# Attention: a batch's choice of experts in nine steps and its statistics in four, between the maxima

### What does this kernel compute?

```python
x = x + ga * _L1_attn_ref(h, ...)      # 16 heads of 8; softmax over 1024 keys
h = _layernorm(x, axis=-1) * (1 + cb) + sb
logits = jnp.einsum('bsd,de->bse', x, Wg)              # 8 experts
P = jax.nn.softmax(logits, axis=-1)
_, topk_idx = jax.lax.top_k(P, 2)
P_topk = P * mask
P_norm = P_topk / (P_topk.sum(axis=-1, keepdims=True) + EPS)
# ... each token's two experts, summed by P_norm
```

### What was edited?

The eight tiles' statistics of a batch (`stats`, one call behind the eighth maximum) become four calls of two tiles each, behind the third to the sixth maximum. The twenty operations of the choice (`choose`, one call behind the eighth maximum) become nine calls of two or three (step 8 of four) operations: two behind the last two maxima of the unit's first loop, seven behind the first seven of its second loop. The operations are the same, but that the first choice is struck out into `r.place` instead of `p`.

```diff
+def dve_best(k, chain, r, i, step):
+    nc, tiles = k.nc, r.tiles
+    p, cand, masks, values, best = (r.scr[n] for n in ("p", "cand", "masks", "values", "r"))
+    rank = k.rank[:].unsqueeze(1).broadcast_to([P, tiles, E])
+    left = p if i == 0 else r.place[:, 0]
+    if step == 0:
+        chain.link(nc.vector.tensor_reduce(values[:, i, :], left[:], AX_X, ALU.max))
+        chain.link(nc.vector.tensor_tensor(cand[:], left[:], wide(values[:, i, :]), ALU.is_equal))
+    elif step == 1:
+        chain.link(nc.vector.tensor_tensor(cand[:], cand[:], rank, ALU.mult))
+        chain.link(nc.vector.tensor_reduce(best[:], cand[:], AX_X, ALU.max))
+    else:
+        chain.link(nc.vector.tensor_tensor(masks[:, i], wide(best[:]), rank, ALU.is_equal))
+        if i == 0:
+            chain.link(nc.vector.scalar_tensor_tensor(out=r.place[:, 0], in0=masks[:, i], scalar=-4.0, in1=p[:], op0=ALU.mult, op1=ALU.add))
...
+                def stats_of(j, i):
+                    tile0 = span(j)[0] + 2 * i
+                    if i == 0:
+                        dve.wait_ge(s_chosen, count(DVE_CHOICES, j, "residual"))
+                        if 0 < j:
+                            dve.wait_ge(s_scaled, count(POOL_SCALES, j - 1, "norm"))
+                    for t in range(2):
+                        chain_r.add(nc.vector.bn_stats(k.bstats[:, t, :], k.X[:, tile0 + t, :]))
+                    chain_r.wait()
+                    for t in range(2):
+                        chain_r.add(nc.vector.bn_aggr(k.MV[:, tile0 + t, :], k.bstats[:, t, :]))
+                    chain_r.wait()
+                    if i == TB // 2 - 1:
+                        all_tiles = slice(span(j)[0], span(j)[0] + TB)
+                        nc.vector.tensor_scalar(whole.spread[:], k.MV[:, all_tiles, 1], LN_EPS, None, ALU.add).then_inc(s_chosen, 1)
+
+                def choose_step(j, i):
+                    if i == 0:
+                        dve.wait_ge(s_taken, count(ACT_TAKES, j, "soft"))
+                        dve_probabilities(k, chain_r, whole)   # 3 operations
+                    elif i < 7:
+                        dve_best(k, chain_r, whole, (i - 1) // 3, (i - 1) % 3)
+                    elif i == 7:
+                        dve_pick(k, dve, chain_r, whole, before, j, s_chosen)
+                    else:
+                        dve_shares(k, chain_r, whole, 1e-9)   # 4 operations
...
                             if u == LAST + 5 and n == 13:
                                 stats(B - 1)
+                            if b >= 0 and at == 4 and n >= TOPS - 2:
+                                choose_step(b, n - (TOPS - 2))
                         best(u + 1)
...
                         if b >= 0 and at == 1 and n == 1:
                             residual(b)
-                    if b >= 0 and at == 1:
-                        stats(b)
+                        if b >= 0 and at == 1 and 2 <= n < 2 + TB // 2:
+                            stats_of(b, n - 2)
+                        if b >= 0 and at == 4 and n < 7:
+                            choose_step(b, n + 2)
                     if b >= 0 and at == 3:
                         shift(b)
-                    if b >= 0 and at == 4:
-                        choose(b)
```

More of the change, by code:

```diff
@@ L1250, in dve_stats, with wide, dve_probabilities, dve_shares @@
     k.nc.vector.tensor_scalar(r.spread[:], k.MV[:, tile0:tile0 + r.tiles, 1], LN_EPS, None, ALU.add).then_inc(done, 1)
+def dve_best(k, chain, r, i, step):
+    nc, tiles = k.nc, r.tiles
+    p, cand, masks, values, best = (r.scr[n] for n in ("p", "cand", "masks", "values", "r"))
+    def wide(v):
+        return v.unsqueeze(2).broadcast_to([P, tiles, E])
+    rank = k.rank[:].unsqueeze(1).broadcast_to([P, tiles, E])
[10 more added lines that the diff above has]
+            chain.link(nc.vector.scalar_tensor_tensor(out=r.place[:, 0], in0=masks[:, i], scalar=-4.0, in1=p[:], op0=ALU.mult, op1=ALU.add))
+def dve_probabilities(k, chain, r):
+    nc, p, v = k.nc, r.scr["p"], r.scr["values"][:, 0, :]
+    chain.link(nc.vector.tensor_reduce(v, p[:], AX_X, ALU.add))
+    chain.link(nc.vector.reciprocal(v, v))
+    chain.link(nc.vector.tensor_tensor(p[:], p[:], v.unsqueeze(2).broadcast_to([P, r.tiles, E]), ALU.mult))
+def dve_shares(k, chain, r, guard):
+    nc, values, inv = k.nc, r.scr["values"], r.scr["r"]
+    chain.link(nc.vector.tensor_tensor(inv[:], values[:, 0, :], values[:, 1, :], ALU.add))
+    chain.link(nc.vector.tensor_scalar(inv[:], inv[:], guard, None, ALU.add))
+    chain.link(nc.vector.reciprocal(inv[:], inv[:]))
+    chain.link(nc.vector.tensor_tensor(values[:], values[:], inv[:].unsqueeze(1).broadcast_to([P, 2, r.tiles]), ALU.mult))
 def dve_pick(k, dve, chain, r, before, j, done):
```

### What did one profiled run look like?

How to read it: one execution, slowest core, us unless ns; L and a number is a source line. 1 busy time by engine, 2 the same in 40 slices (tenths; PEclk the granted TensorE clock), 3 DMA queues, 4 the chain that set the end, 5 groups by cost and what they waited for, 6 DMA issues and landing times. The chain is left out here.

```text
span 1326.6 us, 23493 instructions
## 1 busy us (share of the span) xinstructions
PE 1113.7 (84%) x8588; PEld 549.6 (41%) x8588; DVE 1058.1 (80%) x1700; ACT 890.8 (67%) x1624; POOL 457.7 (35%) x626
## 2 busy tenths in 40 slices
PE   4865599996849999999989989989999896979990
PEld 3642377775512333333323323323323232758870
DVE  7687676776789999989899988999888972766763
ACT  5432344443717889887878887878878684858870
POOL 1013165555701231312206013043023184276662
PEclk9898799999858999999989998989989897989995
DMA  6993000000381233121002000111000014568745
GB/s 235 409 408 151 0 2 0 0 0 7 113 317 41 81 113 103 67 104 26 12 16 91 26 11 16 50 48 44 25 2 2 1 59 160 210 218 279 271 164 190
DMA packets 51100, 135.12 MB, mean 102 GB/s; under 512 B 9946, under 2 KB 16242, under 8 KB 46896
## 3 DMA queue, kind: packets, MB, share of 16 engines
q1 hardware_dynamic: 31648, 74.81, 16.4%
q10 hardware_dynamic: 13328, 46.15, 8.9%
q0 software_dynamic: 6016, 12.74, 2.7%
HBM read 62.87 MB, written 72.25 MB: 102 GB/s over the span
## 5 line engine op out<-in xcount | busy, mean ns | idle before, releaser
L1771 DVE TENSOR_REDUCE halfmax<-p_m 128x2 f32<-128x1024 f32 x512 | 601.1, 1219 | 53.0 <-PE p_m L1601 47.7
L1756 ACT ACTIVATE prob<-p_s 128x512 f32<-128x512 f32 x1024 | 551.8, 595 | 115.2 <-PE p_s L1617 95.1
L1628 PE MATMUL p_out<-prob,Vs 128*32 128x256 f32 x4096 | 335.9, 400 | 23.7 <-ACT xn L1717 16.1
L1601 PE MATMUL p_m<-K,Q 48*128 48x512 bf16 x1024 | 210.2, 408 | 42.1 <-DVE halfmax L1771 31.1
L1617 PE MATMUL p_s<-Q,K 51*128 51x512 bf16 x1024 | 214.2, 390 | 1.0 <-DMA Q<-mrows 0.7
L1628 PEld LDWEIGHTS p_out<-prob,Vs 128*32 128x32 f32 x4096 | 82.2, 109 | 203.9 <-issue 119.9
L1601 PEld LDWEIGHTS p_m<-K,Q 48*128 48x128 bf16 x1024 | 49.8, 93 | 246.8 <-issue 136.4
L907 POOL TENSOR_TENSOR mid_parts<-hT,mid_parts 128x512 fp32r<-128x512 f32 x64 | 84.4, 1319 | 91.4 <-ACT mid_parts L832 91.3
L2074 POOL DMA_INDIRECT results<-scaled,index x92 | 95.2, 1035 | 42.0 <-issue 25.0
L1617 PEld LDWEIGHTS p_s<-Q,K 51*128 51x128 bf16 x1024 | 84.1, 95 | 41.6 <-ACT prob L1756 21.2
L1477 POOL TENSOR_TENSOR mparts<-top,ones 128x16 bf16<-128x16 f32 x32 | 7.7, 242 | 258.2 <-DVE top L1777 235.8
(11 more groups left out here) (420 smaller groups left out, 1792.7 us busy)
## 6 DMA issues: line engine op xcount, KB each, us to landing
slot_rows<-fill ACTq DMA_DIRECT2D x1, 33800.0 KB, 88.4
w_ring<-packed_weights SPq DMA_DIRECT2D x23, 1026.5 KB, 5.3
got<-slot_rows SPq DMA_DIRECT2D x23, 520.0 KB, 5.9
packed_weights<-parcel SPq DMA_DIRECT2D x8, 1024.0 KB, 5.0
Q<-q_parts SPq DMA_DIRECT2D x64, 96.0 KB
K<-k_parts SPq DMA_DIRECT2D x64, 96.0 KB
parcel<-in_L_ffn_W SPq DMA_DIRECT2D x16, 256.0 KB, 5.2
X<-in_L_attn_x ACTq DMA_DIRECT2D x4, 512.0 KB, 6.9
```

The source lines that it names most:

```text
L1601: last = nc.tensor.matmul(pair_of(("top", u, n))[:, par * GN:(par + 1) * GN], Q[rows_of, q, pair, at:at + P], K[rows_of, q, pair, kh * GN: ...
L1628: last = nc.tensor.matmul(p_out[32 * h:32 * h + 32, part * HQ:(part + 1) * HQ], Vs[:, quad(u) % 2, kt, h, :], prob[:, kt % 2, h, part * HQ ...
L1756: nc.scalar.activation(prob[:, kt % 2, h, :], score_tile(4 * kt + h)[:, :], ACT.Exp).then_inc(s_exp, 1)
L1771: nc.vector.tensor_reduce(halfmax[:, u % 2, n, :], pair_of(("top", u, n))[:, :].rearrange("p (a s) -> p a s", a=2), AX_X, ALU.max).then_in ...
```

### How long did it take before?

| | before |
|---|---|
| time, median of 3 | 1330.85 us (1327.39 to 1331.08) |
| the profiled execution: time | 1328.47 us |
| the profiled execution: span | 1326.6 us |
| mean granted TensorE clock | 0.926 |
| PE busy | 1113.7 us (84%) |
| DVE busy | 1058.1 us (80%) |
| ACT busy | 890.8 us (67%) |
| POOL busy | 457.7 us (35%) |

### What was expected?

The prediction took DVE to set the pace in the second attention, 97% busy. Of 11.7 us that DVE lost around the bursts in three batches it took two thirds, 8 us: 1330.85 less 8 gives 1323 us, range 1314 to 1331.

### Did it help?

Change in run time: -0.35%.

| | before | after |
|---|---|---|
| time, median of 20 | 1329.74 us (1324.41 to 1332.04) | 1324.28 us (1315.84 to 1334.69) |
| ratio, 95% interval | | 0.9965 (0.9949 to 0.9982) |
| profiled execution: time | 1328.47 us | 1319.51 us |
| profiled execution: span | 1326.6 us | 1317.7 us |
| mean granted TensorE clock | 0.926 | 0.939 |

The kernel became faster by 0.35%, 4.7 us of 1329.74 by the ratio, with an interval from 0.18 to 0.51%; the medians are 5.5 us apart. Executions of one kernel differ with their mean granted clock: of the changed kernel's twenty, the five shortest took 1315.84 to 1319.76 us at 0.937 to 0.939, and the three longest 1331.27 to 1334.69 us at 0.921. The two profiled executions are 8.9 us apart. To see which part of that is the change's, both spans are cut where the first exponential of unit 0 and the last one of unit 31 stand.

The account below looks back on a forecast made before the run.

Parts of the forecast that it names:

- The low clock as what a burst leaves behind: Second attention: after a burst stops PE, the granted clock is 0.50 and DVE is busy only 1.24 of 2.00 us.
- pauses of under a microsecond: With two to four short operations behind each maximum, PE was to pause for less than a microsecond at a time.
- Its term for the choice: DVE's lost time in the windows behind the choice, 1.8 and 1.7 us, which the change could remove.
- the sum of 11.7 us: DVE's lost time behind choice and statistics, about 3.9 us for a batch and 11.7 us for three.
- The cut by a third: Only two thirds of 11.7 us taken, 8 us: the residual's operation still holds PE up and other waits remain.
- "DVE sets the pace": Second attention: DVE is busy 22.22 of 23.00 us, 97%, in an undisturbed unit's window at clock 1.00.
- The long stop itself: First choice: PE waits 4.1 us in one piece for a free buffer of the maxima; expected to go.
- The statistics' term: DVE's lost time in the windows behind the statistics, 1.5 and 2.8 us, which the change could remove.
- strongest way to be slower: Statistics right behind the residual, ten more PE stops per batch, low clock anyway: 1343 us; slower by over 0.3%: 0.08.

### Why was the prediction right, and where its reasons were not?

The forecast was 1323 us, 8 us less than before, with a range of 1314 to 1331 us and a chance of 0.68 for faster by over 0.3%. Measured: 1324.28 us, ratio 0.9965 (0.9949 to 0.9982), 4.7 us less. The side and the range held; the interval leaves open whether the gain is over 0.3%.

**The main cause.** In the old kernel PE stood still for 3.4 to 4.4 us at once during each choice of experts, and the granted clock was at its lower level, 1.2 GHz, for some 7 us behind it; in a window of 2.00 us there PE was busy 2.00 and DVE only 1.23 us. The pair of units that holds this (the one of the choice and the next) took 47.5, 47.6 and 49.2 us at a mean clock of 0.93. With the choice in nine steps it took 45.4, 45.2 and 48.0 us at 1.00. That is 5.7 us for three batches, more than the 4.8 us by which the attention shrank: a unit that the change doesn't touch got 3.4 us of low clock and 1.35 us longer, and the statistics gave 0.4.

That the clock is the cause is shown: with the choice left in one call, and PE given 18 matmuls of zeros to do while it would stand still, the pair fell to 45.8, 45.9 and 47.7 us at 1.00, and the kernel took 1322.02 us, ratio 0.9945 (0.9924 to 0.9966). DVE's burst and the stop of the real work were all there. Across the runs the first two batches' choice pair took 45.2 to 45.9 us at 1.00, 46.3 to 46.7 at 0.96 and 47.2 to 47.6 at 0.93: nine steps and one call with matmuls of zeros stand at 1.00, three bursts and one choice in one call at 0.96, the other choices in one call at 0.93.

The whole-kernel times of the experiments bear this out less sharply than the pairs. With the choice in three bursts the pair kept 3.4 us of low clock and gave 2.6 us for three batches, half of the gain, yet the kernel took 1322.48 us, ratio 0.9951 (0.9929 to 0.9973). In its profiled execution the statistics' units, in the code of before, were 3.7 us shorter, as less low clock fell into them, and 1.5 us came back behind them. With the choice alone in nine steps such untouched units gave 2.4 of 8.2 us, and in the run with the matmuls of zeros the choice's 5.0 us are part of 6.9.

**The low clock as what a burst leaves behind** was the prediction's mechanism, and it was right for the choice, as were pauses of under a microsecond: the longest were 0.7 to 0.9 us. Its term for the choice was 1.8 and 1.7 us for batches 0 and 1, some 5.2 us for three; measured were 2.1, 2.4 and 1.2 us, 5.7 in sum.

**That the total came near was in part luck.** The forecast's 8 us was two thirds of the sum of 11.7 us: 3.5 us from the choice and 4.3 us from the statistics. The pairs gave 5.7 and 0.4 us. The cut by a third was too much for the choice and far too little for the statistics, and the two errors partly cancelled.

**"DVE sets the pace", 22.22 us busy of 23.00,** was misread. DVE's records of neighbouring operations overlap; four maxima in a row in the kernel before (start, length in us):

```profile
604.08 4.61 DVE L1771 TENSOR_REDUCE halfmax<-p_m 128x2 f32<-128x1024 f32 x4
```

None of them waited for PE. With 1.22 us for the last of them, one starts each 1.13 us. Sixteen of them, with the 0.74 us for the row of best and the two operations that normalise, are 18.8 us in an undisturbed unit of 20.26 us. PE sat idle only 1.0 us of that unit, so it had 19.3 us of work against DVE's 18.8. PE's times are modelled at their ends, so which of the two is the fuller isn't shown; that neither had much room is, and behind the choice PE at 1.2 GHz set the pace, busy 2.00 of 2.00 us. The time that DVE lost there is its wait for a slow PE, which is why a sum of it came out near for the choice.

**The long stop itself** was expected to go. It went only as one piece: PE waited 19.3 us for buffers of the maxima before, in 10 stops of up to 4.4 us, and 19.0 us after, in 35 stops of up to 0.9 us; in the choice pairs of batches 0 and 1 it was 4.3 and 4.5 us before and 4.1 and 4.0 us after.

**The statistics' term, 1.5 us for batch 0 and 2.8 for batch 1 and 6.4 of the 11.7 us for three, was the step that failed.** They gave 0.4 us. Their pairs of units (the one of the statistics and the next) took 48.1, 49.4 and 49.4 us before and 48.0, 49.5 and 49.1 us after. With the statistics alone divided the kernel's ratio was 1.0009 (0.9985 to 1.0034); with the choice alone divided it was 0.995 (0.9931 to 0.997), so nothing is lost without them. Two things are behind it. At the same clock the divided form is dearer: at 1.00 the pair took 47.1 us with one call and 48.0 us with four, at 0.96 or 0.97 it took 48.1 and 49.1 us. Four calls with eight waits take 3.2 us of DVE (0.79 us for each of three, 0.87 for the last) in place of 2.7 us, and they stand right behind the residual's operation of 1.2 us: moved two maxima later, their pair took 0.4 us less, in a single execution. What the other 0.6 us are, the waits or the stops of PE, wasn't tried. And the low clock came all the same. The prediction's strongest way to be slower had that in it, beside a third of a microsecond lost at each of 39 places (13 us, which gives 1344 us and not its 1343). The low clock happened here, the 13 us did not. Windows of the changed kernel through batch 1's statistics (stretch, length, busy time of PE, its weight loads, DVE, ACT and POOL, then the granted clock, DMA share and GB/s):

```profile
782.00:784.00 2.00, 1.24 (x16) 0.27 (x12) 1.90 (x7) 1.08 (x2) 0.00 (x0) 1.00 0.02 5
784.00:786.00 2.00, 1.24 (x14) 0.27 (x12) 1.93 (x6) 1.09 (x2) 0.00 (x0) 0.91 0.04 10
786.00:788.00 2.00, 1.88 (x14) 0.36 (x12) 1.97 (x5) 1.09 (x2) 0.00 (x0) 0.50 0.00 0
```

No stop of PE in them is longer than 0.8 us, PE is busy 1.24 of 2.00 us in two windows, and then the clock is 0.50. The Trainium skill, "TensorE: Matmul & The Clock Gate", section "A second HAM failure mode: psum-queue depth-cycling", tells of a kernel in which PE idles briefly between groups of matmuls, often enough that the clock swings between its levels. These windows agree for the statistics. The windows of the changed kernel's choice in batch 1, with PE busy 1.23 and 1.28 of 2.00 us and the clock at 1.00 throughout, show that it doesn't have to happen.

### What carries over to other kernels?

A burst on another engine that stopped PE cost twice here, by the stop and by the low clock behind it, and dividing it removed only the second. So look up the granted clock (PEclk) behind the burst before dividing anything. Here 18 matmuls of zeros in each stop gave nearly the same, 5.0 us against 5.7 in the pairs, with no change to the other engine's order. Pieces of a divided burst can have a price of their own: the statistics' pair was about 1 us longer at the same clock, and 0.4 us of it went with more distance from other work on the same engine. And where low stretches of the clock come and go, compare the part that you changed at its own clock, and not only whole times.

### What did the runs show of the hardware?

- Of nine choices left in one call and with no matmuls of zeros, six were followed by about 6.8 us at 1.2 GHz and three by 3.4 us; the three in three bursts, with stops of PE of up to 1.8 us, by 3.4 us; the six in nine steps, with stops of up to 0.9 us, by none. Compared within one batch and one form of the code, each 3.4 us of low clock in a pair cost 0.6 to 1.4 us.
- The same code at the same place had its low stretch or not from one batch to the next: the statistics in one call were followed by 0, 3.4 or 6.8 us of it (47.1, 48.1 and 49.4 us for the pair). Batch 1's had 6.8 us of it in the kernel before and none in the runs with the matmuls of zeros and with the choice in three bursts, which leave its own code as it was.
- DVE starts an operation before the record of the last one ends: maxima of 1.22 us follow each other by 1.13 us, statistics of 0.28 us by 0.20 us. In an undisturbed unit of 20.26 us DVE's records cover 19.4 us, while by its starts it is in use for 18.8 us.
